# First layer's router in three steps a group of batches instead of four, its scatters a step sooner, zeroing transfers given out behind keys

## The chip, the core and the metric

The kernel runs on one core of a Trainium2 chip. A core has TensorE (PE in the rows; its weight loads are PEld), VectorE (DVE), ScalarE (ACT), GpSimd (POOL), SyncE (SP), which here only gives out transfers, and 16 DMA engines. The metric is the device time of one launch in microseconds, lower is better; three runs of the kernel before took 906.7, 912.11 and 912.3 us, median 912.11.

## The reference, cut to what matters

Two decoder layers over 16 batches of 128 tokens, width 256. Each layer is attention, cross attention to a context of its own batch, and a mixture of experts, each behind a layer norm and added to x. The change touches the first layer's cross attention stage and the router of its mixture of experts:

```python
x = x + _L0_xattn_ref(_layernorm(x), ctx_2048, ctx_2048)    # 16 heads' scores, softmax, times context
x = x + _L0_ffn_ref(_layernorm(x), ...)

scores = sigmoid(x @ router_w.T)                 # 32 experts
sc = scores + e_bias
group_scores = top_k(sc.reshape(T, 8, 4), 2)[0].sum(-1)
_, gidx = top_k(group_scores, 3)                 # three of eight groups of experts stay
masked = where(smask > 0, sc, 0.0)
_, topk_idx = top_k(masked, 4)                   # four experts a token
topk_w = take(scores, topk_idx); topk_w = 2.5 * topk_w / topk_w.sum()
pos = arange(T * K) - group_start[e_sorted]      # rank of a token within its expert
valid = pos < C                                  # C = 80 slots an expert
Xp = x[slots_token]                              # gather by expert; then 32 small gated MLPs, scattered back
shared = silu(x @ shared_gate.T) * (x @ shared_up.T) @ shared_down.T
```

## The kernel before, in words

All engines run programs written out by hand, each a list of instructions in a fixed order, which wait for one another on counting semaphores. Nothing is scheduled by a planner: the order in the code is the order on the engine.

**The cross attention loop (`cross0_*`).** A software pipeline over steps t = 0 to 19 for 16 batches. In step t TensorE makes the scores of batch t in two halves (`scores(t, 0)` and `scores(t, 1)`, L807), the transposed scores of batch t - 2 (`scores_T`, L830), the weighted sums of batch t - 3 (`weigh`, L783), the transposes of the row maxima of batch t (`maxima`, L843), and for the router the transposes of normed rows (`turn_rows0`, L1379) and the router's logits (`route_logits0`, L1387) of batch t - 6. VectorE takes eight row maxima a step (L984), scales the attention of batch t - 4 (`attend`, L972), makes its layer norm statistics (L435 to L440), and runs the parts of the router. ScalarE makes the shifts `c_mx` from the transposed maxima (L934), the exponentials (L912), the inverse sums (L919, L923), the padded weights (L1034), the normed rows (L1124), and copies logits. GpSimd makes the shifted queries (L1091), adds the attention to x (L1042), and issues the router's scatters. Six PSUM banks are handed round for the scores, so a row maximum of VectorE that is late holds TensorE up. Bank 3 is shared by maxima, turned rows, logits and the router's ranks; `rank_rows0` and `turn_rows0` therefore wait until ScalarE has read the maxima (`mx_ready`), and `turn_rows0` also until VectorE has taken the ranks (`r_taken`).

**SyncE's queue in that loop (`cross0_sync`).** In its turn t it gives out the keys of batch t (eight transfers of 16 KB, L1138), then the transposed context of batch t - 1 (L1143), which waits until ScalarE has padded the weights of batch t - 3, and then extras: in turn 3 the five transfers of `zero_slots` (536 KB each, L2315), in turn 4 eight small loads of the next layer (L2333 to L2339), in turns 4 to 7 four transfers a turn of `zero_back` (512 KB each, L2320). The zeroed buffers in DRAM are `xp_dram`, into which the router scatters rows, and `back_dram`, into which the experts scatter results. All of them go through one queue, in order: the keys of batch t + 1 are given out behind the extras of turn t.

**The router (`route0`).** It handles four batches at a time (RG = 4), four groups g. Its VectorE work is cut in parts: 0 (scores of groups of experts), 1 (top of these), 2 (masking), 3 (top four experts), 4 (one-hot rows `r_hot`, `r_chosen`; signals `m_hot_ready`), 5 (weights), 6 (takes the ranks, signals `r_taken`), 7 (slots; signals `m_slot_ready`). Between 4 and 6 TensorE counts the ranks (`rank_rows0`, L1399 to L1404), five matmuls and more. For groups 0 and 1 parts 2i and 2i + 1 run in the two halves of step 10 + 4g + i, `rank_rows0` in step 13 and step 17. Groups 2 and 3 finish behind the loop, between the shared expert's matmuls (L1413, L1425).

**The scatters (`send_slots`, L1583).** One indirect DMA for each batch and pick, 64 in all, each issued by GpSimd. Before, 21 of them are issued in steps 14 to 19 of the loop (four in each of 14 to 18, one in 19) and 43 behind it. When all 64 have landed (`rows_sent`), SyncE loads the rows of the first experts (L1698), and TensorE starts with them (L1594). Behind that come the 32 experts, and the second layer.

## Time and profile before

| | kernel before |
|---|---|
| three runs, us | 906.7, 912.11, 912.3 (median 912.11) |
| profiled execution, us | 914.68 |
| its span on the core, us | 912.8 |
| granted TensorE clock, mean | 0.924 of full speed |
| TensorE busy | 786.1 us (86%) |
| VectorE busy | 578.0 us (63%) |
| ScalarE busy | 400.5 us (44%) |
| GpSimd busy | 367.6 us (40%) |
| DMA moved | 94.49 MB, mean 104 GB/s |

The span is that from the first to the last instruction, 1.9 us less than the device time of the same execution. A busy share is an average over stages; what a stage waits for is read from its own rows. The cross attention loop stands at 208 to 417 us of the span, the rest of the router with the shared expert up to 465 us, and the experts from 477 us on.

### The profile page before, as it was taken

The numbers are of one execution on the slowest core, as the hardware profiler recorded it, in microseconds if no ns is written. First come the engines' busy times: TensorE is split into PE (matmuls) and PEld (weight loads), VectorE is DVE, ScalarE is ACT, GpSimd is POOL, SyncE is SP. The second block draws the span as 40 slices with busy tenths as digits, with TensorE's granted clock in tenths as the row PEclk, the third lists the DMA queues.
The fourth block names the chain that finished last, engine by engine and source line by source line (L and its number), as shares of the span: only waits on it lengthen the run. The fifth ranks groups of instructions, "written<-read, shape, count | busy, mean of one in ns | idle before, by whom it ended". The sixth has DMA issues, their size and how long they took to land. (4 is left out here: it accounts for less than half of the span.)

```text
span 912.8 us, 21846 instructions
## 1 busy us (share of the span) xinstructions
PE 786.1 (86%) x7619; PEld 493.5 (54%) x7619; DVE 578.0 (63%) x1796; ACT 400.5 (44%) x1067; POOL 367.6 (40%) x496
## 2 busy tenths in 40 slices
PE   1899999888899999988949957998999999889980
PEld 0566666654555555554536635664455555458860
DVE  5878888835445577757716756886555665565554
ACT  1344444321466666652103322443587876214440
POOL 4100001103112323676753546785344465633550
PEclk9989999989899999988978976998799999789995
DMA  4990000001555000240016948320111111124437
GB/s 159 425 408 14 3 2 3 2 2 54 166 217 201 26 25 26 69 137 6 4 32 175 303 148 291 102 88 1 36 37 36 31 54 42 70 81 131 147 114 276
DMA packets 71499, 94.49 MB, mean 104 GB/s; under 512 B 12183, under 2 KB 62513, under 8 KB 70240
## 3 DMA queue, kind: packets, MB, share of 16 engines
q1 hardware_dynamic: 63376, 82.10, 27.4%
q0 software_dynamic: 8016, 11.00, 3.6%
q8 instruction: 63, 1.03, 0.5%
q14 instruction: 44, 0.36, 0.1%
HBM read 50.03 MB, written 52.77 MB: 113 GB/s over the span
## 5 line engine op out<-in xcount | busy, mean ns | idle before, releaser
L912 ACT ACTIVATE c_e<-bank 128x512 f32<-128x512 f32 x256 | 132.1, 603 | 71.3 <-PE bank L830 49.5
L984 DVE TENSOR_REDUCE c_max<-bank 128x2 f32<-128x512 f32 x128 | 83.1, 683 | 68.6 <-PE bank L807 68.5
L446 POOL TENSOR_TENSOR rstd<-moments,minus_half 128x1 f32<-128x1 f32 x80 | 47.8, 602 | 193.3 <-DVE moments L440 193.2
L783 PE MATMUL bank<-c_e,c_vT 128*32 128x256 f32 x1024 | 70.2, 393 | 5.8 <-DVE c_att L972 5.7
L1583 POOL DMA_INDIRECT xp_dram<-both,m_slot x64 | 64.1, 1002 | 20.7 <-issue 19.5
L783 PE MATMUL bank<-c_e,const 128*32 128x256 f32 x1024 | 69.2, 388 | 0.0
L1091 POOL TENSOR_TENSOR c_q<-c_qm,c_mx 128x512 f32<-128x512 f32 x16 | 20.3, 1268 | 111.8 <-ACT c_mx L934 111.8
L830 PE MATMUL bank<-c_q,c_k 32*128 32x256 f32 x512 | 58.4, 414 | 4.4 <-DVE c_max L984 4.0
L2266 POOL DMA_INDIRECT back_dram<-c_e,t_to x39 | 38.0, 973 | 41.2 <-DVE t_to L2220 29.6
L591 ACT ACTIVATE a_pT<-bank 76x512 f32<-76x512 f32 x64 | 32.7, 591 | 49.1 <-PE bank L518 49.1
L783 PEld LDWEIGHTS bank<-c_e,c_vT 128*32 128x32 f32 x1024 | 27.5, 110 | 43.1 <-issue 31.9
L972 DVE TENSOR_TENSOR c_att<-bank,c_inv 128x256 f32<-128x256 f32 x32 | 13.5, 421 | 54.0 <-ACT c_inv L923 54.0
L830 PEld LDWEIGHTS bank<-c_q,c_k 32*128 32x128 f32 x512 | 35.7, 188 | 19.7 <-DVE c_max L984 14.9
L783 PEld LDWEIGHTS bank<-c_e,const 128*32 128x32 f32 x1024 | 32.4, 112 | 24.7 <-issue 6.3
L807 PE MATMUL bank<-c_k,c_qm 32*128 32x256 f32 x512 | 40.1, 415 | 6.3 <-DMA c_k<-in_context 6.0
L1690 POOL DMA_INDIRECT back_dram<-c_e,d_to x32 | 29.4, 920 | 38.0 <-DVE d_to L1677 22.1
L776 PE MATMUL bank<-const 128*128 128x512 f32 x74 | 42.9, 689 | 0.0
L1042 POOL TENSOR_TENSOR x_sb<-c_att,x_sb 128x256 f32<-128x256 f32 x32 | 23.8, 743 | 43.6 <-DVE c_att L972 43.3
L2176 PE MATMUL bank<-wgu,m_hT 128*128 x156 | 40.4, 381 | 0.3 <-ACT m_hT L2199 0.3
L2255 POOL DMA_INDIRECT xp_dram<-both,l_slot x32 | 32.1, 1004 | 15.0 <-issue 8.5
L1185 PE MATMUL bank<-c_k 32*128 32x256 f32 x512 | 37.9, 406 | 0.0
L435 DVE BATCH_NORM_STATS2 bn<-x_sb 128x6 f32<-128x256 f32 x80 | 33.6, 420 | 5.9 <-POOL x_sb L1042 2.8
(298 smaller groups left out, 1834.2 us busy)
## 6 DMA issues: line engine op xcount, KB each, us to landing
xp_dram<-c_e SPq DMA_DIRECT2D x8, 2048.0 KB, 23.0
both<-back_dram SPq DMA_DIRECT2D x24, 512.0 KB, 4.1
back_dram<-both SPq DMA_DIRECT2D x16, 512.0 KB, 4.4
wgu<-in_W_gu SPq DMA_DIRECT2D x32, 256.0 KB, 3.9
d_x<-xp_dram SPq DMA_DIRECT2D x39, 128.5 KB, 2.1
c_vT_in<-in_contextT SPq DMA_DIRECT2D x32, 128.0 KB
wdn<-in_W_down SPq DMA_DIRECT2D x32, 128.0 KB, 4.7
xp_dram<-both SPq DMA_DIRECT2D x5, 536.0 KB, 4.8
```

Of the source, the lines that this page charges most:

```text
L435: count.did(nc.vector.bn_stats(bn6[:, way, :], x_sb[:, b, :]))
L446: nc.gpsimd.tensor_tensor(rstd[:, bass.ds(b, 1)], moments[:, b, 1:2], minus_half[:, 0:1], ALU.pow).then_inc(ready or rstd_ready, 1)
L776: nc.tensor.matmul(bank[:, free, :], ident, const[:, 0:512], start=True, stop=True)
L783: mm = nc.tensor.matmul(bank[32 * j:32 * j + 32, pv, den * D:den * D + D], w, c_e[:, b % 2, par, j, half * D:half * D + D], start=(par == ...
L807: mm = nc.tensor.matmul(bank[:, ring0(t, 8 * par + j), mh * D:mh * D + D], head_rows(c_qm[:, t % 2, par, mh * 128:mh * 128 + 128], j), hea ...
L830: mm = nc.tensor.matmul(bank[:, ring0(t, 4 + 8 * par + j), half * D:half * D + D], head_rows(c_k[:, b % 4, par, half * 128:half * 128 + 12 ...
L912: nc.scalar.activation(c_e[:, b % 2, par, j, :], bank[:, banks[j], :], ACT.Exp, scale=scale).then_inc(cross["e_ready"], 1)
L984: nc.vector.tensor_reduce(c_max[:, t % 2, 0, :, at:at + 1], bank[:, ring0(t, 8 * par + j), :].rearrange("p (a m) -> p a m", a=2), AX.X, AL ...
L1185: mm = nc.tensor.matmul(bank[:, ring1(t, 5 * par + j), half * D:half * D + D], head_rows(c_kn[:, b % 2, half * 128:half * 128 + 128], j), ...
L1583: pool.indirect_dma_start(out=xp_dram, out_offset=bass.IndirectOffsetOnAxis(ap=m_slot[:, b, k:k + 1], axis=0), in_=rows[:, b, :], in_offse ...
L2176: mm = nc.tensor.matmul(bank[:, 6 + (c - 1) % 2, 0:2 * I1], t_xT[:, (c - 1) % 2, t, :], wgu[:, bass.ds(expert[n - 1], 1), t, :], start=(t ...
L2266: pool.indirect_dma_start(out=back1_dram, out_offset=bass.IndirectOffsetOnAxis(ap=t_to[:, n % YBUF:n % YBUF + 1], axis=0), in_=t_y[:, n % ...
```

## The change

Four edits, all in the first layer's router and its surroundings.

1. The router's VectorE parts of groups 0 and 1 take three steps instead of four: parts 0 | 1, then 2 | 3 and 4, then 6 and 7 | 5 and 8, where | separates the halves of a step. The write of `m_slot` is split from part 7 as part 8. The wait on `m_hot_ready` at the head of part 2 is dropped, and part 4 of group 2 moves from just behind the loop to the end of its last step, which leaves its place in VectorE's order as it was.
2. `rank_rows0` runs in steps 12 and 16 instead of 13 and 17, and `turn_rows0` waits for `r_taken` a step earlier.
3. The scatters start in step 13: 4, 5, 5, 2, 4, 4 and 2 in steps 13 to 19, 26 in all, and 38 behind the loop.
4. SyncE gives out `zero_slots` in turn 6 instead of 3, and `zero_back` in turns 7 to 10 instead of 4 to 7.

```diff
@@ cross0_tensor
                 if ranked_at(t):
-                    rank_rows0(pe, t, (t - RG - 9) // RG)
+                    rank_rows0(pe, t, (t - RG - 8) // RG)
...
                 if 6 <= t < NB + 6:
-                    turn_rows0(pe, t, t - 6)
+                    turn_rows0(pe, t, t - 6, (t - RG - 4) // RG)
...
-            turn_rows0(pe, NB + 4, NB - 2)
+            turn_rows0(pe, NB + 4, NB - 2, 2)
...
-            turn_rows0(pe, NB + 5, NB - 1)
+            turn_rows0(pe, NB + 5, NB - 1, 3)
@@ cross0_vector
-            route0(dve, 2, 4)
             hidden0(dve, 0)
-            for part in range(5, 8):
+            for part in range(5, 9):
                 route0(dve, 2, part)
...
-            for part in range(5, 8):
+            for part in range(5, 9):
                 route0(dve, 3, part)
@@ cross0_gpsimd
-            SENT_AT = {RG + 10 + b: [(b, k) for k in range(TOP0)] for b in range(RG + 1)}
-            SENT_AT[NB + 3] = [(RG + 1, 0)]
+            parts = [(b, k) for b in range(NB) for k in range(TOP0)]
+            SENT_AT = {13: parts[0:4], 14: parts[4:9], 15: parts[9:14], 16: parts[14:16],
+                       17: parts[16:20], 18: parts[20:24], 19: parts[24:26]}
...
-            for b in range(RG + 1, NB):
-                for k in range(1 if b == RG + 1 else 0, TOP0):
-                    send_slots(pool, b, k)
+            for b, k in parts[26:]:
+                send_slots(pool, b, k)
@@ cross0_sync
-                if t == 3:
+                if t == 6:
                     zero_slots(sp)
                 if t == 4:
                     load_shift_inputs(sp)
-                for b in range(4 * (t - 4), 4 * (t - 3)):
-                    if t >= 4 and b < NB:
+                for b in range(4 * (t - 7), 4 * (t - 6)):
+                    if t >= 7 and b < NB:
                         zero_back(sp, b)
@@ turn_rows0, ranked_at
-            await_count(pe, r_taken, (t - RG - 5) // RG)
+            await_count(pe, r_taken, taken)
...
-            return t >= RG + 9 and t % RG == 1
+            return t >= RG + 8 and t % RG == 0
@@ route0
             elif part == 2:
-                await_count(dve, m_hot_ready, g)
...
+            else:
+                hold(dve)
                 ts(m_slot[:, at, :], slot, float(SLOTS), None, ALU.min).then_inc(m_slot_ready, 1)
@@ route0_at
-                route0(dve, g, 2 * ((t - RG - 6) % RG) + half)
+                for part in (((0,), (1,)), ((2,), (3, 4)), ((6, 7), (5, 8)), ((), ()))[(t - RG - 6) % RG][half]:
+                    route0(dve, g, part)
```

Since one line went out near the top of the changed code, a line after it has a number one lower in the changed kernel (L1142 for L1143), and from the end of the file on one higher (L2316 for L2315).

SyncE's queue from its turn 3 on: transposed context (L1143), extras, keys (L1138). Before:

```order
L1143 DMA c_vT_in<-in_contextT 128x2x128
L2315 DMA xp_dram<-both 128x1072 x5
L1138 DMA c_k<-in_context 16x256 x8
L1143 DMA c_vT_in<-in_contextT 128x2x128
L2333 DMA f_wshift<-in_shiftT 128x2x256
```

And the changed kernel, the same place and then turn 6:

```order
L1142 DMA c_vT_in<-in_contextT 128x2x128
L1137 DMA c_k<-in_context 16x256 x8
L1142 DMA c_vT_in<-in_contextT 128x2x128
L2334 DMA f_wshift<-in_shiftT 128x2x256
...
L1142 DMA c_vT_in<-in_contextT 128x2x128
L2316 DMA xp_dram<-both 128x1072 x5
L1137 DMA c_k<-in_context 16x256 x8
L1142 DMA c_vT_in<-in_contextT 128x2x128
L2321 DMA back_dram<-both 128x1024 x4
L1137 DMA c_k<-in_context 16x256 x8
```

The five zeroing transfers went from ahead of batch 4's keys to ahead of batch 7's, and the groups of four from ahead of the keys of 5 to 8 to ahead of those of 8 to 11.

TensorE's order at the start of step 16, from the last maxima (L843) on; there are no scores of a batch 16. Before:

```order
L843 MATMUL bank<-const,c_max 128x128 x2
L830 MATMUL bank<-c_q1,c_k 128x256 x8
L783 MATMUL bank<-c_e,c_vT 32x256 x8
L1379 MATMUL bank<-const,both 128x128 x2
```

And the changed kernel:

```order
L843 MATMUL bank<-const,c_max 128x128 x2
L1398 MATMUL bank<-r_chosen,const 128x128
L1400 MATMUL bank<-r_chosen,const 128x96
L1400 MATMUL bank<-r_chosen,const 128x64
L1400 MATMUL bank<-r_chosen,const 128x32
L1403 MATMUL bank<-r_seen,const 128x128
L830 MATMUL bank<-c_q1,c_k 128x256 x8
L783 MATMUL bank<-c_e,c_vT 32x256 x8
```

The ranks of group 1, which stood ahead of step 17's L830, stand now ahead of step 16's.

GpSimd's order at the end of the loop, from step 18's statistics on (L446 and L1118 make a batch's scale and bias, L1583 is the scatter). Before:

```order
L1118 TENSOR_SCALAR row_bias<-moments,rstd 128x1
L1583 DMA xp_dram<-both,m_slot 2560x268 x4
L1042 TENSOR_TENSOR x_sb<-c_att,x_sb 128x256
L446 TENSOR_TENSOR rstd<-moments,minus_half 128x1
L1118 TENSOR_SCALAR row_bias<-moments,rstd 128x1
L1583 DMA xp_dram<-both,m_slot 2560x268
L446 TENSOR_TENSOR rstd<-moments,minus_half 128x1
L1118 TENSOR_SCALAR row_bias<-moments,rstd 128x1
L1583 DMA xp_dram<-both,m_slot 2560x268 x43
```

And the changed kernel:

```order
L1117 TENSOR_SCALAR row_bias<-moments,rstd 128x1
L1584 DMA xp_dram<-both,m_slot 2560x268 x4
L1041 TENSOR_TENSOR x_sb<-c_att,x_sb 128x256
L446 TENSOR_TENSOR rstd<-moments,minus_half 128x1
L1117 TENSOR_SCALAR row_bias<-moments,rstd 128x1
L1584 DMA xp_dram<-both,m_slot 2560x268 x2
L446 TENSOR_TENSOR rstd<-moments,minus_half 128x1
L1117 TENSOR_SCALAR row_bias<-moments,rstd 128x1
L1584 DMA xp_dram<-both,m_slot 2560x268 x38
```

One scatter more stands in step 19, and five fewer behind the loop.

## Rows read from the trace of the kernel before

**Rows 1.** Timeline of TensorE, steps 3 to 7; start us, us, operation, [idle before]

```profile
246.49 2.09 PE L807 MATMUL bank<-c_k,c_qm 32*128 32x256 f32 x16 [3.44 <-DMA c_k<-in_context]
...
261.16 1.15 PE L807 MATMUL bank<-c_k,c_qm 32*128 32x256 f32 x16 [0.49 <-DMA c_k<-in_context]
...
271.85 1.15 PE L807 MATMUL bank<-c_k,c_qm 32*128 32x256 f32 x16
...
283.07 1.15 PE L807 MATMUL bank<-c_k,c_qm 32*128 32x256 f32 x16
```

**Rows 2.** Windows: busy us and count of each engine, PEclk, DMA share, GB/s

```profile
236.00:240.00 4.00, 4.00 (x60) 2.17 (x62) 1.92 (x4) 2.91 (x6) 0.86 (x3) 1.00 1.02 417
...
248.00:252.00 4.00, 4.00 (x28) 2.42 (x24) 2.82 (x5) 0.79 (x2) 1.15 (x3) 0.50 0.71 156
```

**Rows 3.** Timeline of SyncE's DMA queue, turns 3, 4, 6 and 9

```profile
234.37 0.39 SPq L1143 DMA_DIRECT2D c_vT_in<-in_contextT  x1
234.86 4.12 SPq L2315 DMA_DIRECT2D xp_dram<-both  x5
...
245.31 0.47 SPq L2333 DMA_DIRECT2D f_wshift<-in_shiftT  x1
...
249.98 2.94 SPq L2320 DMA_DIRECT2D back_dram<-both  x4
...
271.78 0.39 SPq L1143 DMA_DIRECT2D c_vT_in<-in_contextT  x1
...
305.95 3.65 SPq L1138 DMA_DIRECT2D c_k<-in_context  x8
```

**Rows 4.** DMA issues by kind: transfers, size of one, median us to landing

```profile
c_k<-in_context SPq DMA_DIRECT2D x128, 16.0 KB, 2.1
```

**Rows 5.** Timeline of TensorE, ranks in steps 13 and 17, and what surrounds step 16

```profile
352.10 0.46 PE L1399 MATMUL bank<-r_chosen,const 128*128 128x128 f32 x2 [0.58 <-issue]
...
384.53 0.44 PE L843 MATMUL bank<-const,c_max 128*128 128x128 f32 x2
...
387.41 1.07 PE L783 MATMUL bank<-c_e,c_vT 128*32 128x256 f32 x16 [1.37 <-DVE c_att L972]
...
393.29 0.49 PE L1399 MATMUL bank<-r_chosen,const 128*128 128x128 f32 x2
...
394.60 1.15 PE L830 MATMUL bank<-c_q,c_k 32*128 32x256 f32 x16
...
404.14 1.07 PE L783 MATMUL bank<-c_e,c_vT 128*32 128x256 f32 x16 [2.42 <-DVE c_att L972]
...
405.57 1.94 PE L783 MATMUL bank<-c_e,const 128*32 128x256 f32 x16
```

**Rows 6.** Timeline of ScalarE, step 16: the shifts from the maxima

```profile
385.58 0.86 ACT L934 ACTIVATE c_mx<-bank,const 128x256 f32<-128x256 f32 x2
```

**Rows 7.** Timeline of VectorE, steps 12 and 13, then slots of groups 2, 3

```profile
345.41 0.69 DVE L984 TENSOR_REDUCE c_max<-bank 128x2 f32<-128x512 f32 x1 [0.72 <-PE bank L807]
...
351.54 1.29 DVE L984 TENSOR_REDUCE c_max<-bank 128x2 f32<-128x512 f32 x2 [0.82 <-PE bank L807]
...
425.20 0.17 DVE L1568 TENSOR_SCALAR m_slot<-r_k 128x16 uint32<-128x16 f32 x1
...
445.07 0.32 DVE L1568 TENSOR_SCALAR m_slot<-r_k 128x16 uint32<-128x16 f32 x1
```

**Rows 8.** Timeline of GpSimd: step 15's wait, step 19, scatters behind the loop

```profile
375.21 1.27 POOL L1091 TENSOR_TENSOR c_q<-c_qm,c_mx 128x512 f32<-128x512 f32 x1 [2.37 <-ACT c_mx L934]
...
415.73 1.06 POOL L1583 DMA_INDIRECT xp_dram<-both,m_slot  x1 [0.49 <-issue]
...
418.27 1.06 POOL L1583 DMA_INDIRECT xp_dram<-both,m_slot  x1 [0.23 <-issue]
...
472.58 0.97 POOL L1583 DMA_INDIRECT xp_dram<-both,m_slot  x1 [0.30 <-issue]
```

**Rows 9.** Timeline of TensorE, the first expert's transposes

```profile
477.49 0.50 PE L1594 MATMUL bank<-const,c_e 80*128 80x80 f32 x2 [13.07 <-DMA c_e<-xp_dram]
```

4 lines of the change are left out of this document (2 added, 2 removed).

## The prediction

> **What bounds the kernel now.** The page shows TensorE busy for 86% of the span, so I looked for the places of the first layer's cross attention and router where it is not, or where it works at half speed. I read the timeline of TensorE over the loop first, for waits and for the spacing of the steps, then the windows for the granted clock and the DMA traffic, then SyncE's queue, and last GpSimd's scatters with the wait of the first expert.
>
> Two places stand out. The first is step 4. TensorE waits 3.44 us for the keys of batch 4, until 246.49, and then the same sixteen matmuls take 2.09 us that take 1.15 in steps 5, 6 and 7 [rows 1]. The window behind it has a granted clock of 0.50, the lower of the two levels, 1.2 GHz for 2.4 [rows 2]. The keys are late because five zeroing transfers stand ahead of them in SyncE's queue: these go out at 234.86 [rows 3], and in the window from 236 us the DMA engines are full at 417 GB/s [rows 2]. The second is the end of the stage: TensorE waits 13.07 us before the first expert [rows 9], because GpSimd is still issuing scatters, one every 1.29 us ((472.58 - 418.27) / 42) up to 472.58 [rows 8]. Between these two the loop's steps are about 11.2 us long (271.85 to 283.07 [rows 1]) and TensorE hardly waits.
>
> **The change, part by part.** The sum runs over five terms.
>
> *Term A, step 4 without zeroing.* The wait of 3.44 us goes. The step then took 14.67 us (246.49 to 261.16), the next one, with the same matmuls, 10.69 (261.16 to 271.85): 3.98 more, in which lie the low clock and a wait of 0.49 for batch 5's keys [rows 1]. Together 7.4 us. What is late next: in turn 4 batch 5's keys still stand behind eight small loads, which take 4.67 us to give out (245.31 to 249.98), and the keys themselves take 3.65 without traffic [rows 3]. Turn 4 can begin when step 4 does (as 271.78 in rows 3 stands to 271.85 in rows 1), now 243.05. With 0.47 for the transposed context the keys are out at 251.84, and land 2.1 us later [rows 4], at 253.9; step 5 wants them at 243.05 + 10.69 = 253.7. So 0.2 us of waiting remains. A = -7.2; at the ends -3.4, if only the wait goes and the clock falls anyway, and -7.9.
>
> *Term B, the zeroing in turn 6.* In turn 3 the keys behind these five transfers had landed 12.12 us after the transposed context was given out (234.37 [rows 3] to 246.49 [rows 1]). In turn 6 the corresponding stretch is 11.29 us long (271.78 [rows 3] to 283.07 [rows 1]). Steps 6 and later are longer than step 3, and this is the whole cover that the move gains: the wait shrinks from 3.44 us to 0.8 and does not vanish. Whether 0.8 us lets the clock fall: TensorE waited 1.37 us in step 16 and the next matmuls took 1.07 us, it waited 2.42 us in step 18 and soon after the same count took 1.94 [rows 5]. I take the clock as kept. B = +0.8, with 0 and +7.4 (all of step 4's loss again) at the ends.
>
> The row says 12.12 us. The Trainium skill, page "DMA: Bandwidth & Descriptors", section "Anatomy of one DMA", prices a DMA at about 2.0 us and its bytes by 436 GB/s, which for the five together, 2.74 MB, is an estimate of 8.3 us; the keys would then come in time, B would be 0 and the sum 0.8 us lower. The trace agrees on the rate (417 GB/s), not on when the keys land, so the row decides.
>
> *Term C, the other zeroing.* Four transfers now stand ahead of the keys of batches 8 to 11, in place of 5 to 8. The price of such a group was 0.49 us at batch 5, after the slow step, and nothing at batch 6, where step 6 starts with no wait [rows 1]. Steps 9, 10 and 11 pay it newly; I take 0.13 us each, nearer to batch 6, since their steps are as long as that one. C = +0.4, ends 0 and +2.0 (four times 0.49).
>
> *Term D, the ranks and the parts a step sooner.* The matmuls of the ranks take 1.31 us (393.29 to 394.60 [rows 5]). In step 13 they waited 0.58 us for ScalarE to read the maxima; in step 12 they meet the same wait, so step 12 pays what step 13 saves. Step 16 is different. TensorE is free at 384.9 (384.53 and its transposes [rows 5]), but the ranks wait for ScalarE's second `c_mx`, which ends at 385.58 + 0.86 = 386.44 [rows 6]. They end at 387.75, `scores_T` behind them 1.1 us later, and the weighted sums start at 388.85 and not at 387.41 [rows 5]. Queued behind the waiting ranks are these sums, and on their end hangs ScalarE's chain of inverse sums, for which steps 17 and 18 wait (the 2.42 us in step 18). In step 17 the 1.31 us of the ranks had lain beside that chain, so removing them there gives nothing back. D = +1.3, ends 0.1 (all given back) and 1.5.
>
> VectorE costs nothing. Part 4 goes to the end of step 11. In the first half of step 12 parts 6 and 7 stand where part 4 stood, longer by about 1.3 us (an estimate from VectorE's timeline of step 13), with 0.72 us of idle time behind [rows 7]; the scores they could hold up come some 0.5 us later themselves, because the ranks stand ahead. Part 8 adds 0.2 us ahead of an idle stretch of 0.82 us [rows 7]. Without this cover the price is 0.6 us. The dropped wait on `m_hot_ready` is for something VectorE itself did long before.
>
> *Term E, the scatters.* Steps 13 to 16 take 16 scatters where steps 14 to 16 took 12, and the fifth in step 14 uses 1.29 of the 2.37 us that GpSimd waits before its next `c_q` [rows 8]. Step 19 takes two where it took one. From the first scatter of step 19 (415.73) on there were 44 to issue, now 40, back to back: 4 x 1.29 = 5.2 us less. It needs the slots in time. On the old clock the first scatter of batch 8 would go at 427.3 (415.73 + 1.29 + 2.54 + 6 x 1.29) and that of batch 12 at 447.9; the slots are written at 425.37 and 445.39 [rows 7]. Both come first, by 1.9 and 2.5 us. The 13.07 us wait before the first expert [rows 9] covers more than these 5.2 us, and the chip's other work there ends before. E = -5.2, ends 0 and -6.5 (five scatters).
>
> Behind the first expert nothing changes, and everything moves with it. **Sum: -7.2 + 0.8 + 0.4 + 1.3 - 5.2 = -9.9 us.** The profiled execution took 914.68 us with a span of 912.8; it would take 904.8 with a span of 902.9. It lay 2.6 us above the median of the runs, 912.11, and I predict the median: 902.2 us.
>
> **Rivals.**
>
> *The wait moves with its low clock (R1).* If batch 7's keys are a microsecond or more later than in term B, the clock falls as in step 4 and a step pays 3.5 us more (3.98 - 0.49). For it: nothing but 0.8 us of estimate lies between, and 2.42 us sufficed in step 18. Against it: 0.49 and 1.37 us did not. Time: 902.2 + 3.7 = 905.9.
>
> *The scatters are not what ends the stage (R2).* If the slots of group 2 or 3 come 2 us later on VectorE, or the scatters inside the loop hold up `c_q`, most of term E goes. For it: margins of 1.9 and 2.5 us, less than the 7 us there were. Against it: VectorE's order behind the loop is unchanged, so its times move with TensorE's. Time: 902.2 + 5.2 = 907.4.
>
> *Both pieces better (R3).* Batch 7's keys in time and the ranks of step 16 hidden: 902.2 - 0.8 - 1.3 = 900.1.
>
> *Slower (R4).* The keys of each of the batches 7 to 11 come late enough for the clock to fall. Each such step costs about 4.3 us (3.5 and 0.8). The change is lost from the third such step on (9.9 / 4.3); with all five it is 902.2 - 1.2 + 21.5 = 922.5. For it: five turns with zeroing stand now in steps that TensorE fills. Against it: the group of turn 6 left its step at 11.22 us, with the next matmuls at full speed [rows 1].
>
> **How the numbers follow.** Forecast 0.53, R1 0.18, R2 0.15, R3 0.10, R4 0.04. One percent, about what a measurement of this kernel can tell from no change, is 9.1 us. The forecast passes it by only 0.8 us: of its 0.53 I put 0.43 beyond 1% and 0.10 within. Faster: 0.43 + 0.10 (R3) = 0.53; within 1%: 0.10 + 0.18 + 0.15 = 0.43; slower: 0.04. The range reaches down to 898.5, past R3 and term A's far end, and up to 908.5, past R2; R4 and both of R1 and R2 together lie outside.
>
> **What the changed profile would show.** Right, if step 4 starts without a wait for DMA and the window behind it has a clock of 1.00; if the wait for keys stands at step 7 and is under 1.5 us; if `scores(5, 0)` comes about 7 us sooner; if the ranks of step 16 are followed by weighted sums 1.4 us later in their step; if 38 scatters behind the loop run with no gap longer than 0.3 us and the wait before the first expert is about 8 us. Wrong, if a clock of 0.5 shows behind step 7, if GpSimd waits for `m_slot` between its last scatters, or if the stages behind the experts change their length.

## The result, and the profile of the changed kernel

| | before | changed |
|---|---|---|
| median of 20 runs each, us | 912.52 | 903.97 |
| lowest and highest, us | 906.7, 915.97 | 899.88, 909.63 |
| profiled execution, us | 914.68 | 902.1 |
| its span, us | 912.8 | 900.3 |
| granted TensorE clock, mean | 0.924 | 0.940 |
| TensorE busy, us | 786.1 | 776.2 |

The ratio of the changed kernel to the kernel before is 0.9916, with a 95% interval from 0.9899 to 0.9933: 8.5 us less in the medians, 7.7 us by the ratio. That is faster, but by less than the 1% that my forecast passed by 0.8 us (-9.9, 902.2).

The page's group of the scores, with the mean of one matmul and the idle time before them, is the shortest summary: in the kernel before the mean was 415 ns, and 6.3 us were idle, 6.0 of them for keys.

```profile
L807 PE MATMUL bank<-c_k,c_qm 32*128 32x256 f32 x512 | 38.5, 401 | 3.8 <-DMA c_k<-in_context 3.5
```

**Steps 4 to 7.** All times of the changed profile are to be read against its own start: its first scores begin at 209.59, those of the kernel before at 208.33, in code that is the same. So 1.26 us is taken off each difference. Timeline of TensorE, to be held against [rows 1]:

```profile
243.87 0.44 PE L843 MATMUL bank<-const,c_max 128*128 128x128 f32 x2
244.23 1.15 PE L807 MATMUL bank<-c_k,c_qm 32*128 32x256 f32 x16
...
255.43 1.15 PE L807 MATMUL bank<-c_k,c_qm 32*128 32x256 f32 x16 [0.44 <-DMA c_k<-in_context]
...
266.12 1.15 PE L807 MATMUL bank<-c_k,c_qm 32*128 32x256 f32 x16
...
278.28 1.15 PE L807 MATMUL bank<-c_k,c_qm 32*128 32x256 f32 x16 [1.03 <-DMA c_k<-in_context]
```

Step 4 starts behind the maxima with no wait and at full speed. Step 5 starts at 255.43 and not at 261.16: 5.73 sooner, 6.99 against the start. At step 7 there is the new wait, 1.03 us. The windows (busy us and count of each engine, PEclk, DMA share, GB/s) show the full clock behind step 4, where [rows 2] had 0.50, and hardly any traffic from 236 us, where it was 417 GB/s:

```profile
236.00:240.00 4.00, 4.00 (x56) 2.21 (x59) 1.92 (x4) 3.20 (x7) 1.69 (x3) 1.00 0.24 60
...
248.00:252.00 4.00, 3.95 (x62) 2.06 (x55) 2.25 (x6) 2.52 (x6) 0.27 (x1) 1.00 0.21 44
```

SyncE's queue shows where the zeroing went, behind the context of turn 6 and ahead of the keys of batch 7. Giving out the eight keys takes 6.19 us there; it took 3.65 without traffic [rows 3]:

```profile
266.05 0.39 SPq L1142 DMA_DIRECT2D c_vT_in<-in_contextT  x1
266.54 4.19 SPq L2316 DMA_DIRECT2D xp_dram<-both  x5
270.82 6.19 SPq L1137 DMA_DIRECT2D c_k<-in_context  x8
```

**Steps 16 to 18.** Timeline of TensorE from the maxima of batch 15, which end step 15, to be held against [rows 5]:

```profile
379.73 0.44 PE L843 MATMUL bank<-const,c_max 128*128 128x128 f32 x2
381.75 0.46 PE L1398 MATMUL bank<-r_chosen,const 128*128 128x128 f32 x2 [1.58 <-DVE r_chosen L1539]
...
383.40 2.09 PE L830 MATMUL bank<-c_q,c_k 32*128 32x256 f32 x16
385.42 1.32 PE L783 MATMUL bank<-c_e,c_vT 128*32 128x256 f32 x16
...
402.38 1.34 PE L783 MATMUL bank<-c_e,c_vT 128*32 128x256 f32 x16 [2.42 <-DVE c_att L972]
...
406.84 1.07 PE L783 MATMUL bank<-c_e,c_vT 128*32 128x256 f32 x16
```

The ranks wait 1.58 us. The row names VectorE, but VectorE's `r_chosen` was done at 381.03; what ended last is ScalarE's second `c_mx`, at 380.78 + 0.86 = 381.64:

```profile
380.78 0.86 ACT L934 ACTIVATE c_mx<-bank,const 128x256 f32<-128x256 f32 x2
```

Behind the wait the transposed scores take 2.09 us for the 1.15 of [rows 5], and the window has a clock of 0.89, where the windows on both sides of it (372 to 377 us and 392 to 400 us) have 1.00:

```profile
377.00:392.00 15.00, 13.42 (x167) 8.04 (x163) 9.86 (x39) 9.01 (x23) 7.30 (x9) 0.89 0.70 225
```

The weighted sums start 5.69 us after the last maxima; before it was 2.88 (387.41 - 384.53 [rows 5]).

**The scatters and the first expert.** Timeline of GpSimd, step 19 and behind the loop, against [rows 8]; the first expert below stands against [rows 9]:

```profile
412.44 1.07 POOL L1584 DMA_INDIRECT xp_dram<-both,m_slot  x1 [0.50 <-issue]
413.81 0.97 POOL L1584 DMA_INDIRECT xp_dram<-both,m_slot  x1 [0.31 <-issue]
416.37 1.06 POOL L1584 DMA_INDIRECT xp_dram<-both,m_slot  x1 [0.50 <-issue]
...
422.84 0.97 POOL L1584 DMA_INDIRECT xp_dram<-both,m_slot  x1 [0.30 <-DVE m_slot L1568]
424.11 0.97 POOL L1584 DMA_INDIRECT xp_dram<-both,m_slot  x1 [0.30 <-issue]
...
463.91 0.97 POOL L1584 DMA_INDIRECT xp_dram<-both,m_slot  x1 [0.30 <-issue]
```

The slots of group 2, from VectorE's timeline, and the first expert, from TensorE's:

```profile
422.08 0.45 DVE L1568 TENSOR_SCALAR m_slot<-r_k 128x16 uint32<-128x16 f32 x1
```

```profile
468.74 0.50 PE L1595 MATMUL bank<-const,c_e 80*128 80x80 f32 x2 [9.33 <-DMA c_e<-xp_dram]
```

From the first scatter of step 19 to the last it takes 51.47 us, and it took 56.85 (472.58 - 415.73 [rows 8]). The first expert starts at 468.74 for 477.49: 8.75 sooner, 10.0 against the start of the stage. The rest, code that is the same, took 3.75 us less in this execution (435.3 us from the first expert to the end, now 431.6). In fourteen profiled executions of all the kernels here, the time from the last scatter to the end of the span lay between 436.1 and 440.4 us with no order in it; so this is scatter between executions, and none of it is a gain of the change.

### The profile page after: what moved, and what is told of

The parts are those of the page before. It is cut to its first block and busy times, and to the rows that moved or that the text cites. A ratio compares the mean times of both kernels' runs of the same rounds, so it can differ in the third digit from the quotient of the medians.

```text
span 900.3 us, 21850 instructions
## 1 busy us (share of the span) xinstructions
PE 776.2 (86%) x7619; PEld 487.9 (54%) x7619; DVE 578.0 (64%) x1796; ACT 400.0 (44%) x1067; POOL 364.8 (41%) x496
## 3 DMA queue, kind: packets, MB, share of 16 engines
q8 instruction: 63, 1.03, 0.5%
## 5 line engine op out<-in xcount | busy, mean ns | idle before, releaser
L446 POOL TENSOR_TENSOR rstd<-moments,minus_half 128x1 f32<-128x1 f32 x80 | 47.4, 597 | 193.6 <-DVE moments L440 193.5
L1584 POOL DMA_INDIRECT xp_dram<-both,m_slot x64 | 63.4, 991 | 21.2 <-issue 20.6
L830 PE MATMUL bank<-c_q,c_k 32*128 32x256 f32 x512 | 58.3, 414 | 4.7 <-DVE c_max L984 4.3
L591 ACT ACTIVATE a_pT<-bank 76x512 f32<-76x512 f32 x64 | 32.7, 590 | 48.6 <-PE bank L518 48.6
L830 PEld LDWEIGHTS bank<-c_q,c_k 32*128 32x128 f32 x512 | 35.4, 188 | 20.3 <-DVE c_max L984 15.3
```

The lines of the kernel that those rows point to most:

```text
L446: nc.gpsimd.tensor_tensor(rstd[:, bass.ds(b, 1)], moments[:, b, 1:2], minus_half[:, 0:1], ALU.pow).then_inc(ready or rstd_ready, 1)
L830: mm = nc.tensor.matmul(bank[:, ring0(t, 4 + 8 * par + j), half * D:half * D + D], head_rows(c_k[:, b % 4, par, half * 128:half * 128 + 12 ...
L1584: pool.indirect_dma_start(out=xp_dram, out_offset=bass.IndirectOffsetOnAxis(ap=m_slot[:, b, k:k + 1], axis=0), in_=rows[:, b, :], in_offse ...
```

## The experiments

Each is a kernel of its own. In the table "stage" is the time from the first maxima of the loop (batch 0) to the last scatter, in the profiled execution: it leaves out the code in front and behind, which is the same in all. "Ratio" is to the kernel before, in runs on the same chip. Where only the profile shows a difference, I say so.

| kernel | runs | median us | ratio, 95% interval | stage us |
|---|---|---|---|---|
| before | | 911.84 beside e1 to e4, 910.25 beside e5 to e8, 910.9 beside e9 to e12 | 1 | 257.2 |
| changed | 20 | 903.97 | 0.9916 (0.9899 to 0.9933) | 247.3 |
| e1, zeroing moved alone | 6 | 906.15 | 0.9927 (0.9909 to 0.9945) | 254.0 |
| e2, router alone | 6 | 908.03 | 0.9955 (0.9940 to 0.9969) | 251.2 |
| e3, 14 fillers in step 4 of before | 12 | 910.52 | 1.0006 (0.9974 to 1.0038) | 253.4 |
| e4, changed, old scatter table | 12 | 910.78 | 0.9994 (0.9971 to 1.0017) | 252.5 |
| e5, changed, ranks back in step 17 | 6 | 901.84 | 0.9897 (0.9863 to 0.9931) | 245.6 |
| e6, changed, zeroing spread | 6 | 902.58 | 0.9909 (0.9874 to 0.9945) | 244.5 |
| e7, e5 and e6 | 6 | 900.97 | 0.9889 (0.9852 to 0.9925) | 243.0 |
| e8, changed once more | 12 | 904.81 | 0.9924 (0.9894 to 0.9954) | 250.5 |
| e9, changed, 4 fillers in step 16 | 6 | 903.12 | 0.9919 (0.9894 to 0.9944) | 246.0 |
| e10, changed, nine ahead of the keys | 10 | 911.81 | 1.0001 (0.9974 to 1.0029) | 254.6 |
| e11, 8 fillers in step 4 of before | 12 | 912.07 | 1.0024 (0.9999 to 1.0050) | 256.8 |
| e12, e7 with 4 fillers in step 18 | 5 | 897.38 | 0.9856 (0.9829 to 0.9884) | 242.4 |

### The two halves of the change, each alone (e1, e2)

e1 is the kernel before with only the zeroing moved:

```diff
-                if t == 3:
+                if t == 6:
                     zero_slots(sp)
...
-                for b in range(4 * (t - 4), 4 * (t - 3)):
-                    if t >= 4 and b < NB:
+                for b in range(4 * (t - 7), 4 * (t - 6)):
+                    if t >= 7 and b < NB:
                         zero_back(sp, b)
```

> The kernel before with only the zeroing moved: zero_slots in turn 6, zero_back in turns 7 to 10. My theory (terms A, B, C are independent of the router): 6.0 us faster than before (-7.2 + 0.8 + 0.4), about 906.5 us, with the wait for keys at step 7 near 1 us and no low clock behind it. Rival, in which the wait moves with its low clock (R1): about 2.3 us faster only. Rival, in which the scatters need the zeroing as well: less than 3 us.

e2 is the changed kernel with the zeroing back where it was; router, ranks and scatters are those of the change:

```diff
-                if t == 6:
+                if t == 3:
                     zero_slots(sp)
...
-                for b in range(4 * (t - 7), 4 * (t - 6)):
-                    if t >= 7 and b < NB:
+                for b in range(4 * (t - 4), 4 * (t - 3)):
+                    if t >= 4 and b < NB:
                         zero_back(sp, b)
```

> The change without the move of the zeroing: router in three steps, ranks and scatters sooner, zeroing in turns 3 to 7 as before. My theory: 3.9 us faster than before by the prediction (D +1.3, E -5.2); by the profile of the changed kernel D may be larger, up to 3.0, since the clock fell in step 16: then 2.4 us faster. Rival, in which the sooner scatters bring nothing (R2): 0 to 1.3 us slower. Together with the run that moves the zeroing alone it should give the change's 8.5 us.

Measured by the ratios: -6.7 us for the zeroing and -4.1 us for the router. Both are close to their terms (A + B + C = -6.0, D + E = -3.9). Their sum, -10.8, is 3.1 us more than the change's -7.7. The three intervals are each some 1.3 to 1.7 us wide to a side, together about 2.6. So each half works by itself; that they bring less together than alone is hinted at by these numbers, not shown. In e1's profile step 5 comes 7.15 us sooner against the start (255.41 - 209.73, before 261.16 - 208.33), the A of the changed kernel again. But behind the wait of step 7 the second half of the scores ran at the low clock:

```profile
278.50 1.15 PE L807 MATMUL bank<-c_k,c_qm 32*128 32x256 f32 x16 [1.27 <-DMA c_k<-in_context]
285.49 1.98 PE L807 MATMUL bank<-c_k,c_qm 32*128 32x256 f32 x16
```

This cost 3.0 us: counted from the first maxima, step 7 ended 3.1 us sooner than before and not the 6.0 of the changed kernel. That is rival R1, in a profile where the wait was 0.24 us longer than in the changed kernel's. It is the profile of e1's slowest execution, 912.87 us with a median of 906.15, so it says that the clock can fall there, not that it does so as a rule.

### Was it the low clock of step 4, or the keys? (e3, e11)

Both are the kernel before, in which TensorE works through the wait of step 4 on matmuls that nobody reads, into a free bank, so that the engine stays busy. The last argument of the call is their number, 7 in e3 and 4 in e11. The trace shows each fp32 matmul of this kernel as two, and the text counts as the trace does: fourteen in e3, eight in e11.

```diff
             def scores(t, par):
+                if t == 4 and par == 0:
+                    await_count(pe, S["max_ready"], HX * (t - 1) + 7)
+                    keep_busy(pe, ring0(t, 0), 7)
                 pe.wait_ge(S["ctx_in"][t % 2], 16 * HX * (t // 2 + 1))
```

> The kernel before with seven idle-filling matmuls (identity by a constant, 0.5 us each) on TensorE ahead of the wait for batch 4's keys, into the PSUM bank that the next scores overwrite; nothing else changed. It parts term A in its wait (3.4 us, which stays) and its low clock (3.5 us, which should go). My theory, the low clock follows from the idle wait: 3 to 3.5 us faster than before, about 909.3 us. Rival, the matmuls after the wait are slow because the zeroing traffic slows them or because the keys trickle in: no change, 912.5 us.

> The kernel before with eight filler matmuls (3.5 us) ahead of the first scores of step 4, where TensorE waits 3.44 us for keys; the earlier variant had fourteen (6.17 us) and ran 3.1 us past the keys. Theory (behind step 4 the keys of step 5 are late too, so a clock that is kept up only turns into a longer wait one step on): clock 1.00 from 244 to 256 us, first scores of step 5 at about 261 us as before, now behind a wait of 3 us for their keys, and the same time as the kernel before. Rival (the fallen clock of step 4 was the loss): step 5 starts about 3 us sooner and the kernel is 3 us faster.

The clock did stay up: 1.00 in the windows where [rows 2] had 0.50. The runs show no gain from it: e3's ratio is 1.0006 and e11's 1.0024, and both intervals leave out the 3 us that the clock alone would have been worth. e3 was badly sized: its matmuls took 6.17 us, so that the first scores of step 4 began at 249.58, 2.5 us behind the place where the keys had released them (246.49, and 0.60 for the later start of this loop). e11 is the clean case. Its timeline of TensorE:

```profile
242.78 0.44 PE L846 MATMUL bank<-const,c_max 128*128 128x128 f32 x2
243.06 3.60 PE L776 MATMUL bank<-const 128*128 128x512 f32 x8
246.60 1.15 PE L810 MATMUL bank<-c_k,c_qm 32*128 32x256 f32 x16
...
260.37 1.15 PE L810 MATMUL bank<-c_k,c_qm 32*128 32x256 f32 x16 [3.02 <-DMA c_k<-in_context]
...
266.74 2.09 PE L810 MATMUL bank<-c_k,c_qm 32*128 32x256 f32 x16
```

e3's stage is 3.8 us shorter than that of the kernel before all the same, and the clock of step 4 is not what made it so. At the last maxima e3 is 0.9 us ahead; 2.4 us come between these and the first scatter of step 19, where its clock did not fall (the table of the ranks has it below), and 0.5 us behind that. Its runs show the same spread: six took 906.8 to 908.3 us and six 912.7 to 917.8, and the profile is of the first kind.

In e11 step 4 runs at full speed and ends 3.5 us sooner (256.92 - 215.59 for 260.24 - 215.36), and step 5 waits 3.02 us for its own keys, so that it starts 260.37 - 215.59 = 44.78 us after the first maxima, where it was 261.16 - 215.36 = 45.80. Then the clock falls in step 5 and takes that microsecond back: step 5 ends 1.7 us later than in the kernel before (273.44 - 215.59 for 271.48 - 215.36). So in the kernel before the low clock of step 4 cost at most a microsecond: step 5 started 1.0 us sooner without it in e11, and 0.7 us in e3 (261.07 - 215.96 = 45.11 for 45.80). It lay under a second transfer that was late anyway, the keys of batch 5 behind the `zero_back` of turn 4. No run takes the zeroing of turn 3 away alone. Two rows of SyncE's queue in the kernel before allow an estimate:

```profile
244.84 0.42 SPq L1143 DMA_DIRECT2D c_vT_in<-in_contextT  x1
...
253.02 5.15 SPq L1138 DMA_DIRECT2D c_k<-in_context  x8
```

Turn 4 began at 244.84 and could have begun with an undelayed step 4 at 243.05. Had the rest of the turn kept its pace, batch 5's keys would have come 1.8 us sooner, and not 7. By this estimate most of the 7 us come from moving the zeroing of both turns. My expectation for e3, 3 us from the clock alone, was wrong; for e11 it had been mended.

### The scatters (e4)

The changed kernel with the old table (four scatters in each of steps 14 to 18, one in step 19):

```diff
-            SENT_AT = {13: parts[0:4], 14: parts[4:9], 15: parts[9:14], 16: parts[14:16],
-                       17: parts[16:20], 18: parts[20:24], 19: parts[24:26]}
+            SENT_AT = {14: parts[0:4], 15: parts[4:8], 16: parts[8:12],
+                       17: parts[12:16], 18: parts[16:20], 19: parts[20:21]}
...
-            for b, k in parts[26:]:
+            for b, k in parts[21:]:
                 send_slots(pool, b, k)
```

> The changed kernel with the scatters where they were: 4, 4, 4, 4, 4, 1 in steps 14 to 19 and 43 behind the loop. It undoes term E alone. My theory: 5.2 us slower than the changed kernel, about 909 us, with the wait before the first expert at 13 us again. Rival (R2, the slots set the end): no change against the changed kernel, 904 us.

The ratio goes from 0.9916 back to 0.9994, 7.1 us, with an interval of about 2.6 to a side. In the profile step 19's first scatter stands at 412.44 in both, and the last one at 469.03 and not 463.91:

```profile
469.03 0.97 POOL L1584 DMA_INDIRECT xp_dram<-both,m_slot  x1 [0.30 <-issue]
```

5.12 us for four scatters, 1.28 each. Nothing before them moved, and the first expert followed them (473.84 for 468.74). The last scatter sets the end of the stage. R2 is out.

### The keys of batch 7 (e6, e8, e10)

e6 gives the zeroing out three transfers a turn, behind the context of turns 5 to 11:

```diff
-                if t == 6:
-                    zero_slots(sp)
...
-                for b in range(4 * (t - 7), 4 * (t - 6)):
-                    if t >= 7 and b < NB:
-                        zero_back(sp, b)
+                for i in range(3 * (t - 5), 3 * (t - 4)):
+                    if 0 <= i < 5:
...
+                        zero_slot(sp, i)
+                    elif 5 <= i < 21:
+                        zero_back(sp, i - 5)
```

> The changed kernel with the zeroing given out three transfers a turn, over turns 5 to 11, each behind that turn's keys, and not five at once in turn 6 and four a turn behind it. In the changed kernel the first scores of step 7 waited 1.03 us for keys that were issued behind the five. Theory (a transfer queued ahead of keys delays them by what it moves): the keys of step 7 now have two or three transfers ahead of them and not five, that wait goes, and the kernel is 1.0 us faster than the changed one. Rival (what delays keys is any zeroing that runs beside them): waits of some tenths of a microsecond turn up in steps 6 to 11, and the time is that of the changed kernel or up to 2 us more.

e8 is the changed kernel, nothing edited:

> The changed kernel once more, unedited, on the chip of the three variants of it, so that a difference of 1 or 2 us can be read from runs of one chip. Expected 0.992 of the kernel before, by the result so far. Its profile also shows whether the low clock behind the wait of step 16 (0.89 in the stretch from 377 to 392 us), and the full clock behind the wait of step 7, come in every execution: one run without zeroing moved, but with the same wait of 1.58 us, kept the full clock there.

e10 puts the four `zero_back` of turn 7 into turn 6 too, so that nine transfers (4.8 MB) stand ahead of the keys of batch 7:

```diff
                 if t == 6:
                     zero_slots(sp)
+                    for b in range(4):
+                        zero_back(sp, b)
...
                 for b in range(4 * (t - 7), 4 * (t - 6)):
-                    if t >= 7 and b < NB:
+                    if t >= 8 and b < NB:
                         zero_back(sp, b)
```

> The changed kernel with the four 512 KB zeroing transfers of turn 7 also issued in turn 6, so that nine and not five stand ahead of the keys of batch 7. Theory (transfers of one queue are served in order, so what stands ahead delays by its bytes): 2.1 MB more at the 416 GB/s that the stretch showed are 5.0 us more, so the first scores of step 7 wait about 6 us where they waited 1.03, the clock falls behind that wait, and the kernel is 5 to 8 us slower than the changed one. Rival (a key transfer takes its share beside the zeroing whatever its order): the wait grows by under 2 us, and so does the time.

In e6's profile one wait for keys is left, the 0.47 us of step 5; none stands at steps 6 to 11. Step 7 starts at 278.66, at once behind its maxima of 278.29, and ends 1.06 us sooner than in the changed kernel, counted from the first maxima (71.30 for 72.36). In e10's the wait grew to 5.61 us (expected 6), the clock fell to 0.50, and step 7 ended 8.74 us later:

```profile
281.81 2.09 PE L807 MATMUL bank<-c_k,c_qm 32*128 32x256 f32 x16 [5.61 <-DMA c_k<-in_context]
```

```profile
284.00:288.00 4.00, 4.00 (x24) 2.17 (x26) 2.74 (x5) 1.46 (x4) 1.92 (x5) 0.50 0.06 14
```

The time went with it: 1.0001 for 0.9916, 7.8 us, at the upper end of the 5 to 8 expected. More bytes ahead delay the keys about as the rate says: 4.58 us more wait for 2.1 MB more, where 2.1 MB at 416 GB/s are 5.0.

e8 is the most telling. It is the same program as the changed kernel, with a slightly shorter wait for the same keys (0.91 us for 1.03), and in this execution the clock did fall. Its timeline of TensorE and its window:

```profile
276.84 1.15 PE L807 MATMUL bank<-c_k,c_qm 32*128 32x256 f32 x16 [0.91 <-DMA c_k<-in_context]
...
283.83 2.09 PE L807 MATMUL bank<-c_k,c_qm 32*128 32x256 f32 x16
```

```profile
280.00:284.00 4.00, 4.00 (x32) 1.65 (x25) 0.82 (x2) 3.09 (x7) 1.63 (x5) 0.50 0.77 291
```

In the changed profile the same window had 1.00, and the second scores took 1.15 us. Counted from the first maxima, step 7 ends 3.0 us later in e8 (290.54 - 215.17 for 288.97 - 216.61), and 3.2 us are left of that in the stage (250.5 for 247.3). So the wait of step 7 has two prices in one and the same program: about 1 us, and about 4. Six profiles had that wait with five transfers ahead: it was 1.03 (the change), 1.02 (e4), 1.01 (e5) and 1.19 us (e9) with the clock kept, and 1.27 (e1) and 0.91 us (e8) with the clock fallen. Its length does not decide. What does, these runs don't show.

In time e6 is 902.58 us beside e8's 904.81 on the same chip, 2.2 us less in the medians, but 0.9909 and 0.9924 have intervals that overlap: the removed wait is shown by the profile, its worth in time is not. e6's stage is 2.8 us shorter than the change's, but 1.4 us of that come behind the last maxima, where the clock stayed up in e6 and fell in the change (next section).

### The ranks of step 16 (e5, e9)

e5 puts the ranks of group 1, and the parts of VectorE's work behind them, back to step 17:

```diff
-                    turn_rows0(pe, t, t - 6, (t - RG - 4) // RG)
+                    turn_rows0(pe, t, t - 6, (t >= 12) + (t >= 17))
...
         def ranked_at(t):
-            return t >= RG + 8 and t % RG == 0
+            return t in (RG + 8, RG + 13)
...
+                if g == 1:
+                    at = (((0,), (1,)), ((2,), (3, 4)), ((5,), ()), ((6, 7, 8), ()))
+                for part in at[(t - RG - 6) % RG][half]:
```

> The changed kernel with the ranks of group 1 put back into step 17 (the other three groups keep the three-step router, the scatter table stays that of the change). In the changed kernel TensorE waited 1.58 us ahead of these ranks in step 16, and from the maxima of step 16 (379.73) to the first scatter of step 19 (412.44) it took 32.71 us, where the kernel before took 31.20. Theory (the early ranks cost their wait, and the low clock behind it): no wait ahead of the ranks, that stretch takes 31.2 us again, and the kernel is 1.5 us faster than the changed one. Against it stands that the slots of group 1 come a step later, and the changed table sends four of that group's rows in step 17: those may hold GpSimd for up to 1 us. Expected 1.0 us faster than the changed kernel, between 0 and 1.5. Rival (the end is set by GpSimd's chain of scatters alone, and the wait was hidden): no difference, or slower by what the four scatters of step 17 wait.

(The last maxima are those of batch 15, which end step 15; this text and the next say "of step 16".)

e9 leaves them in step 16 and fills the wait:

```diff
+                if t == 16:
+                    await_count(pe, S["max_ready"], HX * (t - 1) + 7)
+                    keep_busy(pe, ring0(t, 0), 2)
                 if ranked_at(t):
                     rank_rows0(pe, t, (t - RG - 8) // RG)
```

> The changed kernel with four 128x512 matmuls (two calls of its own filler, about 1.76 us at the 0.44 us a matmul of the last filler run) into a free bank, ahead of the ranks of step 16, where TensorE waits 1.58 us. Theory (it is the low clock behind that wait that costs, not the wait): no idle time there, clock 1.00 from 377 to 392 us where the changed kernel had 0.89, and from the maxima of step 16 to the first scatter of step 19 31.3 us where it had 32.7; so 1.4 us faster than the changed kernel's 904. Rival (the wait itself costs): 32.7 us again, no difference.

Two stretches tell what happened, from the last maxima to the weighted sums of step 18, and from these to the first scatter of step 19. TensorE waits the same 2.41 to 2.42 us ahead of those sums in every profile but e12's, which fills that wait.

| profile | ranks of group 1 | clock 377 to 392 us | maxima to step 18 | to the first scatter | both |
|---|---|---|---|---|---|
| before | step 17 | 1.00 | 19.61 | 11.59 | 31.20 |
| e1 | step 17 | 1.00 | 19.60 | 11.69 | 31.29 |
| e5 | step 17 | 1.00 | 19.54 | 11.74 | 31.28 |
| e11 | step 17 | 1.00 | 19.60 | 10.01 | 29.61 |
| e7 | step 17 | 1.00 | 19.54 | 9.98 | 29.52 |
| e3 | step 17 | 1.00 | 19.59 | 9.21 | 28.80 |
| e12 | step 17, wait of step 18 filled | 1.00 | 19.54 | 9.33 | 28.87 |
| changed | step 16 | 0.89 | 22.65 | 10.06 | 32.71 |
| e4 | step 16 | 0.89 | 22.66 | 10.05 | 32.71 |
| e8 | step 16 | 0.89 | 22.68 | 10.11 | 32.79 |
| e2 | step 16 | 1.00 | 21.20 | 10.10 | 31.30 |
| e6 | step 16 | 1.00 | 21.19 | 10.10 | 31.29 |
| e10 | step 16 | 1.00 (385 to 400 us) | 21.18 | 10.10 | 31.28 |
| e9 | step 16, wait filled | 1.00 | 21.20 | 9.21 | 30.41 |

The ranks cost 1.6 us by step 18 (21.2 for 19.6) whenever the clock stays, and 1.5 us more where it fell. e9 separates the two: with the idle time filled the first stretch is that of the kernels whose clock had stayed by itself. Its timeline of TensorE, with the fillers and with full speed behind them:

```profile
381.62 0.44 PE L843 MATMUL bank<-const,c_max 128*128 128x128 f32 x2
381.89 1.88 PE L776 MATMUL bank<-const 128*128 128x512 f32 x4
383.64 0.46 PE L1401 MATMUL bank<-r_chosen,const 128*128 128x128 f32 x2
...
384.92 1.15 PE L830 MATMUL bank<-c_q,c_k 32*128 32x256 f32 x16
```

The second stretch does not hang on the ranks. The kernel before, e1, e3 and e11 have the same code in it, and it took 11.59, 11.69, 9.21 and 10.01 us; e5 and e7 are also the same there, with 11.74 and 9.98. What differs is how long the clock stays down behind the wait of step 18. In the kernel before three groups of sums took 1.94, 1.94 and 1.93 us; in the changed kernel the sums were back at 1.07 by 406.84; in e3, behind the same wait, the clock did not fall:

```profile
403.83 1.07 PE L783 MATMUL bank<-c_e,c_vT 128*32 128x256 f32 x16 [2.42 <-DVE c_att L975]
405.20 1.07 PE L783 MATMUL bank<-c_e,const 128*32 128x256 f32 x16
```

So the low clock of step 18 costs up to 2.5 us, and a different part of it in each execution. With a clock that stays up in both stretches the ranks of step 16 cost 1.6 us over both (e9's 30.41 for e3's 28.80), and nothing of it comes back behind step 18. That the change shows only 1.5 us against the kernel before, where 3.0 were lost by step 18, is owed to the long low clock in that one profile of the kernel before. The six profiles with the ranks in step 16 and no filler all have 10.1 us in the second stretch; whether their place narrows that spread these runs don't settle.

In time, e5's 901.84 us stand beside e8's 904.81 on the same chip, and the profile gives the 1.4 us of the theory (31.28 for 32.71), although GpSimd waits 1.91 us for the slots ahead of the four scatters of e5's step 17 (VectorE's `m_slot` the releaser). It is 3.1 us less by step 18 and 1.7 us more behind it, where e5's clock stayed down long; in e7, with the ranks in step 17 too, it is 3.2 us over both. By the ratios, 0.9897 and 0.9924, the intervals overlap. e9's 0.9919 is not to be told from the change's 0.9916. The cause of the lost time is shown by the profiles; that its removal makes the kernel faster is not shown by either run alone.

### Both mended, and one more wait filled (e7, e12)

e7 is e5 and e6 together. e12 adds four filler matmuls ahead of the weighted sums of step 18, where the wait of 2.42 us stands in both kernels:

```diff
+                if t == NB + 2:
+                    await_count(pe, S["e_ready"], HX * (t - 3) + HX)
+                    keep_busy(pe, ring0(t, 0), 2)
                 if 3 <= t < NB + 3:
                     pe.wait_ge(S["vT_ready"], 2 * (t - 2))
```

> Both edits together: the ranks of group 1 in step 17, and the zeroing three transfers a turn over turns 5 to 11. If both costs add, 2.0 us faster than the changed kernel (between 0.5 and 2.5), so about 902 where the changed kernel is at 904. If neither cost was on the path that sets the end: no difference.

> The variant with both edits (ranks of group 1 in step 17, zeroing spread) with four filler matmuls (1.76 us) ahead of the weighted sums of step 18, where TensorE waits 2.42 us for the division of VectorE and the clock fell behind that wait. Theory (a fallen clock costs what is on the path behind it, here 0.9 us in each of two groups of sums): clock 1.00 up to step 19, the first scatter of step 19 up to 1.5 us sooner, and 1 us faster than the variant without it. Rival (another fall of the clock comes a few microseconds on instead): no difference.

e7 came out at 900.97 us, 0.9889, 3.8 us below e8 where 2.0 were expected (the intervals overlap), and its stage is 4.3 us shorter in the profile: 0.8 by the end of step 7, 3.2 from the last maxima to the first scatter of step 19 (29.52 for 32.71), where the clock behind step 18 came back sooner than in e5 besides. e12 is the fastest kernel here: 897.38 us, ratio 0.9856, and its interval (0.9829 to 0.9884) lies wholly below that of the change (0.9899 to 0.9933). In its profile the wait of 2.42 us shrank to 0.16 and the sums behind took 1.07 and 1.07 us:

```profile
395.98 1.98 PE L776 MATMUL bank<-const 128*128 128x512 f32 x4 [0.27 <-ACT c_e L915]
398.12 1.07 PE L783 MATMUL bank<-c_e,c_vT 128*32 128x256 f32 x16 [0.16 <-DVE c_att L975]
```

The first scatter of step 19 came 28.87 us after the last maxima, for 29.52 in e7's profile. That is 0.65 us, of an expected 1.5 at most; against the profiles with a long low clock there (31.2 to 31.3 in the kernel before, e1 and e5) it is 2.3 to 2.4. e3 reached 28.80 with no filler at this place. So the fillers can save only what the clock would have taken in that execution. The medians differ by 3.6 us, more than the two profiles account for, and e7's and e12's intervals overlap. That the three edits together beat the change is shown; what the fillers alone are worth is not.

## Why the prediction came out as it did

**The time** came 1.8 us above the forecast, 903.97 for 902.2. The mechanism held, with every wait that it removes and adds at its place. The profiled execution gave the forecast sum nearly exactly (-10.0 at the first expert), the runs less, and the closeness of the profile is in part luck: it is measured against a profile of the kernel before in which the clock stayed down long behind step 18. The mean granted clock of that execution was 0.924, and no other execution of the kernel before in the later sets of runs, 63 of them, had less than 0.926. Term by term, in the profile of the change:

| term | predicted | measured |
|---|---|---|
| A, step 4 without zeroing | -7.2 | -7.0 (6.99 at step 5; 6.9 in e4, 7.15 in e1) |
| B, five transfers ahead of the keys of step 7 | +0.8 | +0.9, or +3.9 in another execution |
| C, zeroing in turns 7 to 10 | +0.4 | 0.0 |
| D, ranks in step 16 | +1.3 | +3.0 by step 18, +1.5 by step 19; +1.6 where the clock stays (e9 against e3) |
| E, scatters | -5.2 | -5.4 (5.1 in e4) |

**A was right**, and its reasoning too, though for one part I had not seen why. The far end of -3.4, "if only the wait goes and the clock falls anyway", priced the low clock as half of the term. e11 shows that in the kernel before the low clock was covered by the late keys of batch 5 and cost at most 1 us, so that this end priced the wrong thing. The other end, -7.9, counts the wait of 0.49 us twice, since it lies in the 3.98 already; 3.44 + 3.98 = 7.4 us was all there was. The forecast came right because it followed the keys of batch 5 as well, down to 0.2 us; they waited 0.44.

**B is where the step failed.** "I take the clock as kept. B = +0.8." The wait was 1.03 us, as forecast within 0.2, and R1 named the other outcome, with 3.5 us more and a chance of 0.18. What was wrong is to treat it as one outcome for the kernel. The same program does both: kept in the profile of the change, fallen in e8's, a further 3.0 us. It fell in two of six profiles that had this wait; at that share B is about 0.9 + 3.0 / 3 = 1.9 us on average, an estimate from six profiles. With it the sum is -8.8 and the median 903.3, with 904.0 measured. "0.49 and 1.37 us did not" let the clock fall was no argument: 0.91 us did. The 8.3 us that the prediction set beside its row of 12.12 fitted less well; the last section has it.

**C was a little high**: from the end of step 7 to that of step 15 it takes 90.76 us, and took 90.77. The four transfers ahead of the keys of batches 8 to 11 are hidden there, and so is what the change does to TensorE and VectorE in steps 12 and 13; R4 did not come. e5, with the same zeroing, waited 0.34 us for keys at step 10.

**D was mis-sized, and the right sum hid it.** The place, the waiting instruction (ScalarE's `c_mx`), and the sums as what is queued behind it were as predicted; the wait was 1.58 us for 1.54 foreseen. The working gave sums 1.44 us later (388.85 - 387.41) and the sum took 1.3, the length of the ranks. With the clock kept it is 1.5 in step 16 (e2: 4.38 for 2.88) and 1.6 by step 18. In the profile of the change it was 2.81, because here too the clock fell, and the working for D never asked whether it would, although B did for a wait of half that length. "So removing them there gives nothing back" held where the clock stayed up (e9 and e3: 9.21 us each behind step 18). The two things that cancel to +1.5 are the low clock of step 16, which the prediction left out, and a longer low clock behind step 18 in the profile of the kernel before, which has nothing to do with the ranks. Averaged over the profiles, the two stretches take 30.2 us in the kernel before, e1, e3 and e11 and 32.7 in the change, e4 and e8, so that D is about +2.5. With this and the mean of B the sum is -7.6 us, an estimate from few profiles, and the runs gave -7.7 by the ratio.

**E was right.** 38 scatters behind the loop, with gaps of 0.30 us. The slots of group 2 were there at 422.53 (422.08 + 0.45), and the scatter that wants them, the ninth from step 19 on, went at 424.11: 1.6 us of margin, 1.9 forecast. For group 3 it was 4.6 us (the scatter at 444.74, the slots at 440.17), 2.5 forecast. The row at 422.84 names `m_slot`, but it is the last scatter of batch 7, whose slots were long there; its 0.30 us are the usual gap between two. The wait of the first expert is 9.33 us for the 8 forecast.

**The chances.** Faster by over 1% had 0.53 and within 1% 0.43. The measured -0.84% is within. The forecast lay 0.8 us from the border and the expected cost of R1, 0.18 x 3.7 = 0.7 us, nearly filled that gap; a chance of one in three for R1 would have put the two cases the other way round.

## What to carry to other kernels

When two loads in a row are late, taking away the low clock behind the first gains little by itself, here at most 1 us: follow the second before you price the first. A wait of 1 us on TensorE in a stretch that it otherwise fills has two prices, its own length and some 3 us of low clock more, and which one comes up can differ between executions of one program; price it as a mean, and ask the same question at every wait that a change adds. Before you put a difference between two profiles down to an edit, look at a wait that the edit leaves alone: here the unchanged wait of step 18 alone moved the same code by up to 2.5 us. A few large transfers queued ahead of small ones that something waits for are better spread over several turns: e6's profile lost the wait of step 7 by it, though its runs don't show the gain.

## What the runs showed of the hardware that I had not expected

- TensorE's clock fell behind waits of 0.91 and 1.27 us and stayed behind waits of 1.01 to 1.19 us at the same place; behind the same 1.58 us it fell in the change, e4 and e8, which have the zeroing of the change, and stayed in e2, e6 and e10, which have another; whether that is the reason is open. With matmuls in the wait it stayed in all four variants that had them (e3, e9, e11, e12).
- Behind the same 2.42 us of step 18, with no matmuls in the wait, the clock fell in eleven profiles and stayed in two (e3, e9), and what followed up to the first scatter of step 19 took 9.2 to 11.7 us.
- The keys behind five zeroing transfers took 6.19 us to give out for 3.65 without traffic, 0.77 us a transfer for 0.46. The Trainium skill, page "DMA: Bandwidth & Descriptors", section "Anatomy of one DMA", prices a DMA of GpSimd's path at about 2.0 us and its bytes by 436 GB/s. For the five transfers that is an estimate of 8.3 us, by which step 7 would not wait; but they go by SyncE's queue, a path that this price is not given for. The wait was 1.03 us, so the row of the kernel before was the better guide. For what is added ahead (e10) the rate did well: 4.6 us measured for 5.0.
- Code that is the same, from the last scatter to the end, took from 436.1 to 440.4 us in the profiled executions: a difference of 4 us between the spans of two profiles says nothing, unless it is read inside the stage.
